# Four instead of three buffers between the normalisation and the store of the router's rows

### Which function is being tuned?

```python
def _ln_t(v, eps=1e-05):
    m = jnp.mean(v, axis=-1, keepdims=True)
    s = jnp.var(v, axis=-1, keepdims=True)
    return (v - m) / jnp.sqrt(s + eps)

def _L1_ffn_ref(hidden_states, router_gate, expert_gate_up, expert_down):   # 8 experts, top 2
    hs = hidden_states.reshape(-1, 512)
    probs = jax.nn.softmax(hs @ router_gate.T)
    topk_scores, topk_idx = jax.lax.top_k(probs, 2)
    ...
    x = hs[token_slots]                       # rows sorted by expert
    ...                                       # gate/up, silu, down of each row's expert
    out = jnp.zeros_like(hs).at[token_slots].add(out_rows * scores_sorted[:, None])

x = x + _L1_conv_ref(_ln_c(x), ...)
t = _to_tokens(x)                             # 4608 tokens of 512 channels
t = t + _L1_ffn_ref(_ln_t(t), ...)
```

### What does the change do?

A fourth buffer of two tiles, XNx, is laid over memory that the mixer's input weights and the later combination use at other times. Pairs now go round four buffers, so the copy of an even tile waits, from tile 8 on, for the store of the pair four before it instead of three. Everybody who waits for all stores waits on four semaphores, each with the count that its buffer has (nine pairs in a half no longer divide evenly).

```diff
+XNB = XNR // LG + 1
...
+        routed = ExitStack()
+        XNx = sb("XNx", [P, LG, CH], f32, routed)
+        routed.close()
...
-        xn_stored = ring_of("xn_stored", XNR // LG)
+        xn_stored = ring_of("xn_stored", XNB)
...
+        def xn_buffer(g):
+            at = g % XNB * LG
+            return XN[:, at:at + LG, :] if at < XNR else XNx[:, :, :]
+        def xn_tile(t):
+            return xn_buffer(t // LG)[:, t % LG, :]
+        def xn_stores(b, h):
+            return 16 * h * len(range(b, NLG, XNB))
...
-                    for g in range(XNR // LG):
-                        pool.wait_ge(xn_stored[g], 16 * (h + 1) * NLG // (XNR // LG))
+                    for b in range(XNB):
+                        pool.wait_ge(xn_stored[b], xn_stores(b, h + 1))
...
-                                  XN[:, g * LG % XNR:g * LG % XNR + LG, :]).then_inc(xn_stored[g % (XNR // LG)], 16)
+                                  xn_buffer(g)).then_inc(xn_stored[g % XNB], 16)
...
-                        act.activation(XN[:, t % XNR, :], XN[:, t % XNR, :], ACT.Identity, scale=RS[:, t:t + 1],
+                        act.activation(xn_tile(t), xn_tile(t), ACT.Identity, scale=RS[:, t:t + 1],
...
-                        if t >= XNR and t % LG == 0:
+                        if t >= XNB * LG and t % LG == 0:
                             g = t // LG
-                            act.wait_ge(xn_stored[g % (XNR // LG)], 16 * (h * NLG // (XNR // LG) + g // (XNR // LG)))
-                        act.activation(XN[:, t % XNR, :].rearrange("p (b k n) -> p b k n", b=2, k=2),
+                            act.wait_ge(xn_stored[g % XNB], xn_stores(g % XNB, h) + 16 * (g // XNB))
+                        act.activation(xn_tile(t).rearrange("p (b k n) -> p b k n", b=2, k=2),
...
-                    v.bn_stats(ST6[:, g % 2, t % LG, :], XN[:, t % XNR, :]).then_inc(lst_done, 1)
+                    v.bn_stats(ST6[:, g % 2, t % LG, :], xn_tile(t)).then_inc(lst_done, 1)
```

More of the change, by code:

```diff
@@ L531, in _ @@
             sp.wait_ge(scored, 2)
-            for g in range(XNR // LG):
-                sp.wait_ge(xn_stored[g], 2 * 16 * NLG // (XNR // LG))
+            for b in range(XNB):
+                sp.wait_ge(xn_stored[b], xn_stores(b, 2))
             low = [sp.value_load(low_stores[0:1, r:r + 1], min_val=16, max_val=16 * NM) for r in range(2)]
@@ L1043, in patch @@
                     act.wait_ge(scored, 1)
-                    for g in range(XNR // LG):
-                        act.wait_ge(xn_stored[g], 16 * NLG // (XNR // LG))
+                    for b in range(XNB):
+                        act.wait_ge(xn_stored[b], xn_stores(b, 1))
                 for t in range(TL):
@@ L1678, in mixer @@
                     if k == 0:
-                        for g in range(XNR // LG):
-                            v.wait_ge(xn_stored[g], 16 * (h + 1) * NLG // (XNR // LG))
+                        for b in range(XNB):
+                            v.wait_ge(xn_stored[b], xn_stores(b, h + 1))
                     else:
```

### Where does the old version spend its time?

The page is one execution under the profiler, slowest core; times in us unless marked ns, Lnnn a source line. Parts: engine busy times, 40 slices in busy tenths (PEclk is TensorE's granted clock), DMA queues, the critical chain, the costliest instruction groups (busy, mean ns, idle before and its releaser), DMA issues. The chain is left out here.

```text
span 1232.3 us, 18131 instructions
## 1 busy us (share of the span) xinstructions
PE 1052.6 (85%) x5916; PEld 885.8 (72%) x5916; DVE 732.0 (59%) x1414; ACT 474.8 (39%) x987; POOL 385.1 (31%) x304
## 2 busy tenths in 40 slices
PE   6876797789879997797898999889878999999975
PEld 3554697779877786686797767667757888888853
DVE  5777667977556458866485434665448334443326
ACT  3361136422223245224512434733552344443333
POOL 1105136424431115112202333631331443334311
PEclk9976899799889998898989999999988999999985
DMA  8317158666785376656464356552671689986557
GB/s 284 131 54 264 62 168 286 212 216 224 258 269 175 131 272 211 242 187 254 171 240 155 137 203 232 196 193 91 227 257 64 214 323 332 360 327 217 182 215 257
DMA packets 93366, 261.60 MB, mean 212 GB/s; under 512 B 10024, under 2 KB 46856, under 8 KB 77408
## 3 DMA queue, kind: packets, MB, share of 16 engines
q1 hardware_dynamic: 58216, 172.60, 39.2%
q0 software_dynamic: 14912, 49.82, 11.4%
q10 hardware_dynamic: 20152, 38.02, 9.8%
HBM read 168.59 MB, written 91.82 MB: 211 GB/s over the span
## 5 line engine op out<-in xcount | busy, mean ns | idle before, releaser
L611 POOL TENSOR_TENSOR sb_ring<-sb_raw,sb_ring 128x1024 fp32r<-128x1024 f32 x48 | 127.3, 2658 | 249.8 <-ACT sb_ring L1179 222.0
L671 PE MATMUL ps<-sb_xnH,sb_ring 128*128 128x288 f32 x512 | 168.6, 329 | 38.7 <-POOL sb_ring L611 14.6
L964 PE MATMUL ps<-sb_w,sb_xtH 128*128 x344 | 152.8, 444 | 16.1 <-DVE sb_hh L1803 14.2
L634 POOL DMA_INDIRECT y_dram<-sb_ysb,sb_target x86 | 87.5, 1017 | 241.9 <-ACT sb_ysb L1260 224.7
L672 PE MATMUL ps<-sb_xnH,sb_ring 128*128 128x288 f32 x512 | 159.6, 312 | 0.0
L673 PE MATMUL ps<-sb_xnL,sb_ring 128*128 128x288 f32 x512 | 159.1, 311 | 0.0
L1796 DVE TENSOR_TENSOR sb_xtL<-ps,sb_xtH 128x512 fp32r<-128x512 f32 x86 | 59.4, 691 | 138.9 <-ACT sb_xtH L1240 128.5
L966 PE MATMUL ps<-sb_w,sb_xtH 128*128 x344 | 138.3, 402 | 0.0
L965 PE MATMUL ps<-sb_w,sb_xtL 128*128 x344 | 137.5, 400 | 0.0
L671 PEld LDWEIGHTS ps<-sb_xnH,sb_ring 128*128 128x128 f32 x512 | 104.2, 203 | 46.1 <-POOL sb_ring L611 15.6
L672 PEld LDWEIGHTS ps<-sb_xnH,sb_ring 128*128 128x128 f32 x512 | 104.7, 205 | 2.7 <-issue 2.6
(11 more groups left out here) (243 smaller groups left out, 2322.1 us busy)
## 6 DMA issues: line engine op xcount, KB each, us to landing
w_dram<-sb_ring SPq DMA_DIRECT2D x48, 1024.0 KB, 6.8
sb_w<-w_dram SPq DMA_DIRECT2D x48, 1024.0 KB
sb_ring<-w_dram SPq DMA_DIRECT2D x24, 1024.0 KB, 7.6
sb_raw<-in_w_ffn SPq DMA_DIRECT2D x24, 512.0 KB, 4.4
sb_raw<-in_w_ffn SPq DMA_DIRECT2D x48, 256.0 KB, 4.7
sb_X<-in_x SPq DMA_DIRECT2D x16, 576.0 KB, 8.7
xn_dram<-sb_XN ACTq DMA_DIRECT2D x18, 512.0 KB
sb_g<-y_dram ACTq DMA_DIRECT2D x18, 512.0 KB
```

The source lines that it names most:

```text
L611: pool.tensor_tensor(to[:, 1, :], raw[:, r % 2, :], to[:, 0, :].bitcast(f32), ALU.subtract)\
L634: pool.indirect_dma_start(y_dram[h], bass.IndirectOffsetOnAxis(ap=target[:, h, m:m + 1], axis=0), ysb[:, r, :], None).then_inc(y_stored[r] ...
L671: pe.matmul(out_ap, w[0], xh, start=start, stop=False)
L964: pe.matmul(PS[:, 1, :], xtH[:, i % 2, k, :], wh, start=k == 0, stop=False)
```

### How long did it take before?

| | |
|---|---|
| time, median of 3 runs | 1230.15 us (1225.18 to 1233.59) |
| profiled execution, span | 1232.3 us |
| busy: TensorE, VectorE, ScalarE, GpSimd | 85%, 59%, 39%, 31% |
| DMA, mean over the span | 212 GB/s |
| copies to XN (L1158), both stages | 36, median 597 ns |
| ScalarE idle before those copies, ended by a store from XN | 35.5 us in 12 waits |
| steps of the chain that ended last that are stores from XN | 2% of the span |

### Did it help?

Change in run time: -1.2%.

With four buffers the kernel takes 1218.69 us (median of 11 runs, 1211.64 to 1226.9). The kernel before, run beside it, took 1234.02 us (11 runs, 1225.18 to 1239.31). The ratio is 0.9879, with a 95% interval from 0.9853 to 0.9905: 1.2% or about 15 us faster. The profiled execution took 1218.7 us, with a span of 1216.9 us against 1232.3 us.

The account below looks back on a forecast made before the run. ScalarE's copies waiting on recently issued stores were taken to starve TensorE in both router stages. Terms 8.7 + 1.8 + 4.6 = 15.1 us, less 2 us, gave 13 us and 1217 us, range 1207 to 1228 us.

Parts of the forecast that it names:

- The sum: Both router stages: 8.7 + 1.8 + 4.6 = 15.1 us, less 2 us, gives 13 us faster.
- The term of the first stage, 10.5 us: First router stage, 568 to 580 us: 8.7 us of lost TensorE time, plus about 1.8 us of lowered clock afterwards.
- The term of the second stage, 4.6 us: Second router stage: TensorE waits 4.6 us for the logits that follow the delayed copies, counted as gain.
- The 2 us that the forecast took off: Deduction of 2 us: stores and weight loads meet at a DMA share near 0.9, and the router's VectorE chain wait stays.
- The 10 us one leaves at most a stub that TensorE's two banks of slack hide.: First router stage: with a fourth buffer, the copy waits for a store issued about 5 us sooner, nearly hiding the slow store.
- The wait for the router's own chain on VectorE: Second router stage: TensorE's 4.4 us wait for the router's own VectorE chain stays.
- The way in which it could have ended slower,: TensorE outruns weight loads, overlapping stores delay expert tiles: gain lost plus some 5 us, 1235 us; slower by over 1%: 0.03.

### Why was the prediction right?

**The main cause.** ScalarE's copy of a router tile waited for a store of 512 KB that it had issued only one tile before, so the store's latency stood in ScalarE's queue, and TensorE ran dry behind it. With the old wait put back beside the new buffer the kernel took 1234.03 us against 1234.17 us of the kernel before (ratio 1.0008, 0.9971 to 1.0044), so this wait is the whole of the 15 us, within 4 to 5 us. ScalarE's idle time ahead of the copies fell from 35.5 us to 7.5 us; about half of what ScalarE was freed of reached the end of the kernel.

**The sum.** 15.1 us less 2 us, 13 us, was forecast, and 1217 us; measured were 1218.69 us, with the kernel before at 1234.02 us in the same runs, so the gain was 15 us. That it came out so close is in part luck. The term of the first stage, 10.5 us, was too large: with the old wait put back there the kernel was 5.9 us slower than with the whole change, and with the new wait there alone 8.6 us faster than before. The term of the second stage, 4.6 us, was too small: 6.3 and 9.0 us by the same two readings, each with about 4 us to either side. As far as these readings go the two errors cancelled. And the forecast of 1217 us started from three runs of before with a median of 1230.15 us; over more runs it lies 4 us higher.

**First stage: 8.7 us of idle TensorE and 1.8 us of clock behind one slow store, all to be won back.** The mechanism was right and the sum too large. The stage, first to last copy, shrank from 46.6 to 39.2 us, but only 4.9 us of that is idle time of TensorE; the other 2.5 us are work that moved behind the stage. The clock was not won back with four pairs: from 580 to 586 us it was 0.72 after and 0.70 before, and busy time per matmul stayed at 0.136 us. With five pairs it was 1.00 over the whole stage. The 2 us that the forecast took off for stores and weight loads meeting are neither shown nor refuted. From the last copy to the first gather the kernel after took 1.5 us longer than the kernel before, but a second trace with the same first stage (the old wait in the second stage alone) took 0.4 us less.

**"The 10 us one leaves at most a stub that TensorE's two banks of slack hide."** This step failed. The copy of tile 10 (the first tile is 0) still waited 6.20 us, and TensorE 4.0 us. The store took as long as before (10.7 us, before 10.5 us), and one more pair moved the start of the wait from 0.45 to 4.5 us after the store's issue, by 4.1 us, which is the time that the two copies in between take. The DMA engines were full (share 1.04 at 414 GB/s) with two stores and the weight stream. With the weight blocks beside the store halved the wait fell to 5.14 us; with a fifth pair of buffers it fell to 1.35 us, and the stage to 35.5 us. The Trainium skill, "DMA: Bandwidth & Descriptors", section "Queues, rings and completion order", says that each engine takes turns between the queues for which it has work, a packet at a time. By that rule a small store does not overtake a block on the other queue, nor wait for all of it, but shares with it. The trace agrees in that both queues moved while the store was open: in the 10.5 us before, 272 packets (0.52 MB) on the store's queue and 493 packets (3.23 MB) on the weights'. That is not one for one, and no run tests the turns themselves.

**Second stage: 4.6 us of TensorE's wait for the logits.** This term was too small. The stage shrank by 7.5 us, from 51.4 to 43.9 us. All traces with the old wait there had 51.4 to 54.8 us, all without it 43.8 to 44.4 us. The price was taken from one row of waits, the logits' own, and the stage holds more: between the first and the last of the logits' matmuls TensorE's idle time fell from 5.6 us to none, its busy time by 1.0 us with the same 273 matmuls, and the last copy came 0.9 us closer behind them. VectorE's wait for the delayed copies fell from 16.4 to 2.7 us. TensorE's waits from 840 to 945 us of the kernel before had this row too:

```profile
PE ps L964 <- DVE sb_hh L1803: 4.0, 4, 2.7
```

And the same stretch of the kernel after:

```profile
PE ps L889 <- DVE sb_R L1659: 4.1, 1, 4.1
...
PE ps L982 <- DVE sb_hh L1821: 1.1, 2, 0.7
```

These 2.9 us less of waiting for the experts' hidden rows (L964 before, L982 after) are not shown to be the change's. With the old wait put back in both stages, as slow as the kernel before, the row was 1.7 us, and in one trace with five pairs it was 2.6 us. Inside the stage (843 to 905 us) it was 1.2 us before, 0.8 us with the old wait put back and nothing after. The wait for the router's own chain on VectorE, 4.4 us before, stayed at 4.1 us, as forecast.

**The way in which it could have ended slower,** TensorE outrunning its weight loads and the expert tiles held back, did not happen. TensorE's waits for its weight blocks from 550 to 620 us were 4.7 us against 3.7 us before, and 2.0 us in the second trace with this first stage. The expert tiles between the stages took 200.8 us instead of 200.2 us, and 201.4 to 202.3 us in the traces with the old wait put back.

Open stays how the gain splits exactly between the stages: with the old wait in the first stage alone the ratio to the kernel before was 0.9927, in the second alone 0.993, each with 0.3% to either side. Open is also why TensorE's clock stayed at 1.00 behind the slow store of the second stage in the trace of the kernel before, and fell to a mean of 0.94 over the stage in both traces with the old wait put back there, which took 54.1 and 54.8 us instead of 51.4 us.

### What carries over to other kernels?

An engine that issues a store and later waits for its buffer keeps the store's latency in its own queue; price it by the slowest store of the stage, with the traffic beside it, and count how many steps lie between issue and wait. Each further buffer buys the time of its steps and no more: where the copies came close together one pair bought some 4 us against a store of 10.7 us, and left work for a fifth; where they came further apart the same pair hid a store of 8.9 us but for 0.7 us. A row of waits with the delayed tile's name can under-price such a wait: here it said 4.6 us, TensorE's idle time in the stage was 5.6 us, and the stage shrank by 7.5 us. And a row that differs between two traces is the change's only if it comes back when the old wait is put back.

### What did the runs show of the hardware?

- Stores of 512 KB landed in 2.7 us at the least, 3.2 us in the median and 10.7 us at the most in one execution of the kernel after. The slowest was beside a weight stream that filled the DMA engines (share 1.04, 414 GB/s); one of 10.3 us in the second stage was beside 1.29 MB of gathers and stores of the experts' tiles and 1.84 MB on SyncE's queue (share 1.00, 371 GB/s).
- The gap behind the slow store of the first stage cost clock as well: TensorE's granted clock was 0.50 in the stretch from 574 to 580 us before, in which TensorE was busy 0.52 us, and 0.71 after. With five pairs it was 1.00 over the whole first stage.
- The price of that clock, where it fell in the second stage: with the old wait put back in both stages, 280 matmul records took 47.84 us of busy time at a mean of 0.94, against 45.17 us for 281 records at 1.00 in the kernel before.
